# A deformable-convolution and expert layer: 21 of 72 sampling points on TensorE instead of 18, and the experts' biases added by one matmul

## The chip, the cores and the metric

The kernel runs on one core of a Trainium2 chip. The metric is the device time of one launch in microseconds (us), the median of three runs. All data is float32.

## The reference, cut to what matters

The program is a four-layer network on an image tensor of 4 x 64 x 64 pixels with 128 channels, 16,384 tokens. The change touches the last layer alone. Its two halves, with b = 4 images, G = 8 groups, 32 channels a group and K = 9 points a group, so 72 sampling points per token:

```
v = (x @ v_w + v_b).reshape(b, h, w, 8, 32)
deform = ((x @ qd_w + qd_b) + prior) * sigmoid(x @ qs_w + dscale) * 6.0   # x and y offset of each point
weights = x @ qw_w + qw_b                                                 # one weight for each point
samp = bilinear sample of v at (pixel + deform), zero outside the image
out = einsum('bhwgkc,bhwgk->bhwgc', samp, weights).reshape(b, h, w, 256) @ out_w + out_b

probs = softmax(tokens @ router_w.T)              # 8 experts, the best 2 kept, weights rescaled to sum 1
for e in range(8):
    h = gelu(tokens @ w1[e] + b1[e])
    y = h @ w2[e] + b2[e]
    out = out + combine[:, e:e+1] * y
```

Layer norms stand ahead of both halves and residual sums behind them.

## The kernel before, in words

The tokens are cut into 128 tiles of 128 tokens. The last layer first prepares two tables: the values of the first two groups, laid out as windows of 9 image columns, stay in SBUF (`window_table`, L3164; the `table` tile); the values of the other six groups go to DRAM as quads, the four neighbouring pixels of a sample side by side (`pixel_pairs`, L3221; `l3c_quads`).

Then comes one long loop in which the two halves of the layer run together. Each engine has a list of parts, and one pass through the list is a turn; four turns make a lap. A part carries a lag: a part with lag 1 works in turn n on tile n-1. The order of work on an engine is the order of its list, written out by hand (the calls of `skewed_turns`, L83 is its loop); between engines stand semaphore waits, one count for each named step (`need` waits, `did` counts).

**The gathered points.** 54 of the 72 points of a token lie in the six sparse groups. GpSimd (POOL) issues one indirect DMA for each point of a tile (L2829), nine to a group, into `l3c_taps`. There is one buffer for each group: the gathers of a group wait until VectorE has summed that group of the tile before. VectorE multiplies a group's four corners by their weights (L2934) and sums them (L2936); these two are the part `mixed(g)`.

**The windowed points.** The other 18 points go three at a time, a triple, over three engines. TensorE copies the three points' table rows across the partitions (`spread(m)`, L2781), ScalarE turns them into hat functions (`hat(m)`: four Abs, L2747, and a Relu, L2750), TensorE multiplies the hats with the windows (`sets(m)`, 24 matmul records, L2796) into three PSUM banks, and VectorE multiplies each bank by the weights along x (`wide(m)`, L2922). Every nine points a sum (L2926) closes a group. A set needs its bank back from the `wide` of the triple before; so TensorE can be one triple ahead of VectorE and no more.

**The other parts.** `query` (TensorE, L2770) and `points` (VectorE, L2844 to L2872) find where the samples lie; between two steps of `points` ScalarE takes a sigmoid (L2737), which stands in ScalarE's list behind `hat(2)`. `windows` (VectorE, L2882 to L2899) prepares the windowed points. `turned` and `out` bring the sampled values through the output weights, `added` adds them to the resident x.

**The experts** work on groups of four tiles, some turns later. Once a lap `normed` (L3101 to L3110) and `gates` (L3128 to L3145, a chain of small VectorE operations) find the two experts of each token and their gates; TensorE's part of it transposes the tokens (L3050) and multiplies by the router (L3054). In each turn two experts pass: `up` (L3062), a Gelu on ScalarE (L3036), `down` (L3072 and, for each of four tiles, a matmul L3073 that adds the expert's bias by picking a row of `b2` with a constant 8x128 selector), and `unit` on VectorE (L3153), which adds the gated result.

Of the kernel before, what the change touches and what calls it, by code (L numbers as in the profile page):

```python
# [5 lines left out]
F32 = mybir.dt.float32  # L6
BF16 = mybir.dt.bfloat16
I32 = mybir.dt.int32
ALU = mybir.AluOpType
# [5 lines left out]
P = 128  # L15
# [3 lines left out]
G = 4  # L19
# [2543 lines left out]
def layer3(nc, s, t):  # L2563
# [15 lines left out]
    assert SETS == 3 * TRIPLES and TRIPLES == SPARSE and SLABS * P == WINDOWS * H and WINDOW == 8  # L2579
# [4 lines left out]
    with ExitStack() as stack:  # L2584
# [16 lines left out]
        table = m.sbuf("l3c_table", [P, B, DENSE, SLABS, WIDE])  # L2601
# [11 lines left out]
        with ExitStack() as tables:  # L2613
# [10 lines left out]
            with nc.Block() as block:  # L2624
                @block.gpsimd
                def _(q):
                    q.iota(own_id[:], [[0, 1]], base=0, channel_multiplier=1).then_inc(ids_set, 1)
                    q.iota(rows_id[:], [[P // W, IMAGE_TILES]], base=0, channel_multiplier=0).then_inc(ids_set, 1)
                    q.iota(entry_id[:].rearrange("p (g k) -> p g k", g=SPARSE),
                           [[COLS, SPARSE], [0, K]], base=SPARSE * COLS + 1, channel_multiplier=0).then_inc(ids_set, 1)  # L2630
# [4 lines left out]
                def _(v):  # L2635
                    c = Chain(v, step)
                    v.memset(zeros[:], 0.0).then_inc(zeroed, 1)
                    v.wait_ge(ids_set, 5)
# [27 lines left out]
        window_table(nc, s, "l3w", v_w[:, 0:DENSE * CV], v_b[:, 0:DENSE * CV], table, DENSE, CV)  # L2666
# [3 lines left out]
        with ExitStack() as sampling:  # L2670
            ms = Memory(nc, sampling)
            moe = SampledExperts(s, ms, t)
            xp = ms.sbuf("l3c_xp", [C, 2, P])
            scales = ms.sbuf("l3c_scales", [P, 2, POINTS])
            place = ms.sbuf("l3c_place", [P, POINTS, 2])
# [3 lines left out]
            inside = moe.cut(P, 2 * FAR).rearrange("p (n a) -> p n a", a=2)  # L2679
# [7 lines left out]
            done = moe.cut(P, C)  # L2687
# [21 lines left out]
                            for n in ([f"spread{m + 1}"] if m + 1 < TRIPLES else []) + [f"set{3 * m + i}" for i in range(3)]])  # L2709
# [6 lines left out]
            mix = Steps(ms.sem("l3c_mix"), [n for m in range(TRIPLES) for n in [f"wide{3 * m + i}" for i in range(3)]  # L2716
                                            + ([f"dense{3 * m // K}"] if (3 * m + 3) % K == 0 else []) + [f"weighted{m}", f"summed{m}"]])
            add = Steps(ms.sem("l3c_add"), ["biased", "added"])

            with nc.Block() as block:  # L2720
# [11 lines left out]
                def _(a):  # L2732
# [6 lines left out]
                    def hat(m):  # L2739
                        def body(n, k):  # L2740
# [5 lines left out]
                            for j in range(SLABS):  # L2746
                                last = a.activation(hats[:, m % 2, j, :], ps_wide[:, 0:3 * P], ACT.Abs, bias=slab_row[:, j:j + 1])  # L2747
                            act_hat.did(last, f"apart{m}")
                            act_hat.need(a, f"apart{m}", n)
                            act_hat.did(a.activation(hats[:, m % 2, :, :], hats[:, m % 2, :, :], ACT.Relu, bias=1.0, scale=-1.0), f"hat{m}")  # L2750
                        return body

                    def turned(n, k):
# [3 lines left out]
                    gates, unit = moe.on_scalar(a)  # L2757
                    skewed_turns(a, TILES, [(1, hat(1)), (UNITS_LAG, unit(0)), (1, hat(2)), (0, query), (UNITS_LAG, unit(1)), (1, hat(3)),
                                            (1, hat(4)), (2, turned), (1, hat(5)), (GATES_LAG, gates), (0, hat(0))], unroll=G)

                @block.tensor
                def _(p):
# [22 lines left out]
                    def sets(m):  # L2785
                        def body(n, k):
                            act_hat.need(p, f"hat{m}", n)
                            for i in range(3):
# [5 lines left out]
                                for j in range(SLABS):  # L2794
                                    values = table[:, bass.ds(n // IMAGE_TILES, 1), number // K, j, :].rearrange("p b w -> p (b w)")
                                    last = p.matmul(ps_set[i][:, 0:WIDE], hats[:, m % 2, j, i * P:(i + 1) * P], values, start=(j == 0), stop=(j == SLABS - 1))  # L2796
# [3 lines left out]
                    def turned(n, k):  # L2800
                        mix.need(p, f"summed{TRIPLES - 1}", n)
# [11 lines left out]
                    gates, up, down = moe.on_tensor(p)  # L2813
                    skewed_turns(p, TILES, [(1, spread(1)), (1, sets(0)), (0, query), (UNITS_LAG, up(0)), (1, spread(2)), (1, sets(1)),
                                            (UNITS_LAG, down(0)), (UNITS_LAG, up(1)), (1, spread(3)), (1, sets(2)), (UNITS_LAG, down(1)),
                                            (1, spread(4)), (1, sets(3)), (2, turned), (1, spread(5)), (1, sets(4)), (2, out),
# [564 lines left out]
```

## Time and profile before

| | |
|---|---|
| median of three runs | 20047.38 us (20046.53 to 20071.61) |
| the profiled execution, its own time | 20075.92 us |
| its span, first to last instruction | 20073.9 us |
| first gather of the last layer issued / last one | at 11276.5 us / at 19931.8 us of the span |
| busy in the span | PE 13963.3, VectorE 10977.9, ScalarE 5484.1, POOL 9412.7 us |

Times are read as us from the start of the span. PE is TensorE, PEld its weight loads, DVE VectorE, ACT ScalarE.
### The profile page before, as it was taken

What the parts mean: (1) busy time and instruction counts of PE and PEld (TensorE: products, weight loads), DVE (VectorE), ACT (ScalarE), POOL (GpSimd) and SP (SyncE); (2) the same over time, 40 slices, a digit from 0 to 9 for tenths busy, and PEclk for the clock granted to TensorE, in tenths of its full rate; (3) what the DMA queues carried; (4) which work ended last, traced back from release to release, by engine and by line L of the source; (5) the groups of instructions that cost most, each with busy time, mean ns of one, the idle gap of its engine ahead of it and who ended that gap; (6) DMA issues with size and microseconds to landing.
All of it is one profiled execution on the core that took longest, in us unless ns stands there. A gap on an engine that the chain in (4) does not pass through costs nothing. (4 is left out here: it accounts for less than half of the span.)

```text
span 20073.9 us, 247210 instructions
## 1 busy us (share of the span) xinstructions
PE 13963.3 (70%) x66798; PEld 10581.1 (53%) x66799; DVE 10977.9 (55%) x24610; ACT 5484.1 (27%) x9357; POOL 9412.7 (47%) x9924
## 2 busy tenths in 40 slices
PE   0183284236588788888595578888888888888887
PEld 0182132122355588888463366666666666666665
DVE  9922233532777533333213467676767766667675
ACT  0010121223232211111122233333334333433332
POOL 0000403121100177777200477777777777777775
PEclk9555597558799655555695688888888888888887
DMA  0051011111000111111003422222222222222222
GB/s 25 17 67 46 31 50 50 27 46 52 16 12 11 16 8 8 8 8 8 5 0 71 82 54 54 54 54 54 54 54 54 54 54 54 54 54 54 54 54 55
DMA packets 974513, 795.44 MB, mean 40 GB/s; under 512 B 554271, under 2 KB 839247, under 8 KB 972365
## 3 DMA queue, kind: packets, MB, share of 16 engines
q0 software_dynamic: 315936, 525.94, 11.4%
q1 hardware_dynamic: 657390, 253.25, 6.0%
q8 instruction: 348, 5.70, 0.1%
q10 hardware_dynamic: 576, 8.39, 0.1%
q14 instruction: 263, 2.15, 0.0%
HBM read 619.52 MB, written 167.86 MB: 39 GB/s over the span
## 5 line engine op out<-in xcount | busy, mean ns | idle before, releaser
L2829 POOL DMA_INDIRECT l3c_taps<-l3c_quads,l3c_entry_at x6912 | 6548.8, 947 | 2122.5 <-issue 2062.8
L2796 PE MATMUL l3c_ps_set<-l3c_table,x_turned 128*128 (+1 forms) x18432 | 5216.1, 445 | 1022.8 <-DVE x_turned L2922 994.2
L2796 PEld LDWEIGHTS l3c_ps_set<-l3c_table,x_turned 128*128 128x128 f32 x18432 | 3812.1, 211 | 2212.5 <-DVE x_turned L2922 846.7
L2301 POOL DMA_INDIRECT l2m_taken<-l2f_table,l2m_source x2192 | 2073.6, 946 | 708.1 <-issue 703.8
L2747 ACT ACTIVATE x_turned<-l3c_ps_wide,l3c_slab_row 128x384 f32<-128x384 f32 x3072 | 1532.0, 582 | 2766.6 <-PE l3c_ps_wide L2781 2756.7
L2934 DVE TENSOR_TENSOR l3c_taps<-l3c_taps,l3c_ps_corner 128x1152 f32<-128x1152 f32 x768 | 1037.1, 1350 | 1793.7 <-DMA l3c_taps<-l3c_quads,l3c_entry_at 1793.3
L2936 DVE TENSOR_REDUCE x_turned<-l3c_taps 128x32 f32<-128x1152 f32 x768 | 1637.4, 2132 | 26.4
L2781 PE MATMUL l3c_ps_wide<-ident,x_turned 128*128 128x128 f32 x4608 | 765.1, 309 | 567.9 <-ACT x_turned L2747 557.3
L2750 ACT ACTIVATE x_turned<-x_turned 128x1536 f32<-128x1536 f32 x768 | 1140.0, 1484 | 24.3
L2922 DVE TENSOR_TENSOR x_turned<-l3c_ps_set,x_turned 128x288 f32<-128x288 f32 x2304 | 931.3, 451 | 379.5 <-PE l3c_ps_set L2796 326.4
L2781 PEld LDWEIGHTS l3c_ps_wide<-ident,x_turned 128*128 128x128 f32 x4608 | 686.4, 214 | 752.7 <-ACT x_turned L2747 581.8
L2393 PE MATMUL l2m_ps_dst<-l2f_at_dst,l2m_hot_t 128*128 x4400 | 979.7, 361 | 2.1 <-ACT l2m_hot_t L2370 2.0
L2393 PEld LDWEIGHTS l2m_ps_dst<-l2f_at_dst,l2m_hot_t 128*128 128x128 f32 x4400 | 971.8, 333 | 2.7 <-issue 2.6
L2401 PEld LDWEIGHTS l2m_ps_out<-l2m_message,l2m_hot 128*128 128x128 f32 x4384 | 969.0, 333 | 0.0
L2356 DVE TENSOR_TENSOR l2f_sums<-l2f_sums,l2m_ps_out 128x20 f32 x2184 | 382.1, 175 | 1038.0 <-DVE l2f_sums L2356 840.0
L2401 PE MATMUL l2m_ps_out<-l2m_message,l2m_hot 128*128 128x20 f32 x4384 | 942.9, 372 | 0.0
L2383 PE MATMUL l2m_ps_turn<-ident,l2m_hot 128*128 128x128 f32 x2200 | 540.9, 427 | 464.9 <-DVE l2m_hot L2323 464.9
L2079 DVE TENSOR_TENSOR x_turned<-x_turned 128x2048 f32<-128x2048 f32 (+1 forms) x442 | 744.9, 1737 | 6.1 <-ACT x_turned L2101 0.6
L2926 DVE TENSOR_REDUCE x_turned<-x_turned 128x32 f32<-128x2592 f32 x256 | 730.5, 2853 | 8.8
L2383 PEld LDWEIGHTS l2m_ps_turn<-ident,l2m_hot 128*128 128x128 f32 x2200 | 431.6, 224 | 490.1 <-issue 264.2
L1013 POOL DMA_INDIRECT l0r_row<-l_results,l0r_at x256 | 257.7, 1006 | 835.5 <-DVE l0r_at L1031 762.1
L2365 ACT ACTIVATE l2m_message<-l2m_shifted 128x32 f32<-128x32 f32 x274 | 63.0, 230 | 2136.4 <-DVE l2m_shifted L2337 2136.4
(647 smaller groups left out, 19553.2 us busy)
## 6 DMA issues: line engine op xcount, KB each, us to landing
l3c_taps<-l3c_quads,l3c_entry_at POOLq DMA_INDIRECT x6912, 2.5
l3c_quads<-l3c_two_rows SPq DMA_DIRECT2D x520, 96.0 KB, 2.4
l2m_taken<-l2f_table,l2m_source POOLq DMA_INDIRECT x2192, 2.6
s_mix<-in_L_conv_weights SPq DMA_DIRECT2D x64, 512.0 KB, 10.1
l_slots<-l0z_empty SPq DMA_DIRECT2D x1, 18432.0 KB, 66.5
l0e_row<-l_slots SPq DMA_DIRECT2D x72, 256.0 KB, 2.8
l_results<-l0e_result SPq DMA_DIRECT2D x72, 256.0 KB, 2.4
l_slots<-l1z_empty SPq DMA_DIRECT2D x1, 10240.0 KB, 37.6
```

Of the source, the lines that this page charges most:

```text
L2301: q.indirect_dma_start(taken[:, k, j, :], None, table, bass.IndirectOffsetOnAxis(ap=source[:, k, j:j + 1], axis=0)).then_inc(gathered[k], 16)
L2383: last = p.transpose(ps_turn[j // HALF][:, (j % HALF) * P:(j % HALF + 1) * P], hot[:, k, j, :], s.ident[:])
L2393: last = p.matmul(ps_dst[k][:, 2 * heads * j:2 * heads * (j + 1)], hot_t[:, k, j, :], at_dst[:, bass.ds(b, 1), :].rearrange("p b r -> p (b ...
L2401: last = p.matmul(ps_out[k][:, j * ROW:(j + 1) * ROW], hot[:, k, j, :], message[:, k, j, :], start=True, stop=True)
L2747: last = a.activation(hats[:, m % 2, j, :], ps_wide[:, 0:3 * P], ACT.Abs, bias=slab_row[:, j:j + 1])
L2750: act_hat.did(a.activation(hats[:, m % 2, :, :], hats[:, m % 2, :, :], ACT.Relu, bias=1.0, scale=-1.0), f"hat{m}")
L2781: last = p.matmul(ps_wide[:, i * P:(i + 1) * P], one, s.ident[:], start=True, stop=True)
L2796: last = p.matmul(ps_set[i][:, 0:WIDE], hats[:, m % 2, j, i * P:(i + 1) * P], values, start=(j == 0), stop=(j == SLABS - 1))
L2829: q.indirect_dma_start(taps[:, g, j - g * K, :], None, quads, bass.IndirectOffsetOnAxis(ap=entry_at[:, k, j:j + 1], axis=0)).then_inc(fetc ...
L2922: mix.did(v.tensor_tensor(prods[:, number % K, :, :], values, across, ALU.mult), f"wide{number}")
L2934: mix.did(v.tensor_tensor(pixels, pixels, over(weights, P, 4 * K, CV), ALU.mult), f"weighted{g}")
L2936: mix.did(v.tensor_reduce(sampled[:, k % 2, (DENSE + g) * CV:(DENSE + g + 1) * CV], pixels.rearrange("p q c -> p c q"), AX, ALU.add), f"su ...
```

## The change

Three of the nine points of the third group go from the gathers to the windows: 21 points are now windowed, in seven triples, and 51 gathered, six in the first gathered group and nine in each of the other five. The window table holds three groups instead of two; the quads are unchanged. A sum over the three extra points (`extra`) is added to what the gathered six gave (`joined`).

The experts' biases are no longer added in `down`. Once a lap the gates, 8 for each token, are transposed by TensorE (`tilted`), copied by ScalarE, and multiplied with `b2` (`bias`, four matmuls); VectorE adds the result to the sum's start. `tilted` stands first in the turn behind `gates`.

Several buffers move into the space that this leaves, and the lists of the engines are written anew.

```
-    DENSE, SPARSE = WINDOW_GROUPS, GROUPS_V - WINDOW_GROUPS
-    SETS, FAR = DENSE * K, SPARSE * K
-    TRIPLES, BANKS = SETS // 3, 3
+    SETS, BANKS = WINDOW_POINTS, 3
+    DENSE, TABLED, FAR = SETS // K, -(-SETS // K), POINTS - SETS
+    SPARSE, TRIPLES, SHARED = GROUPS_V - DENSE, SETS // 3, SETS % K
+    gathered = [slice(max(0, g * K - SHARED), (g + 1) * K - SHARED) for g in range(SPARSE)]
...
-        window_table(nc, s, "l3w", v_w[:, 0:DENSE * CV], v_b[:, 0:DENSE * CV], table, DENSE, CV)
+        window_table(nc, s, "l3w", v_w[:, 0:TABLED * CV], v_b[:, 0:TABLED * CV], table, TABLED, CV)
...
-            taps = ms.sbuf("l3c_taps", [P, SPARSE, K, 4 * CV])
+            in_turned = 3
+            first_taps = [moe.cut(P, (at.stop - at.start) * 4 * CV).rearrange("p (k c) -> p k c", c=4 * CV) for at in gathered[:in_turned]]
+            later_taps = ms.sbuf("l3c_taps", [P, SPARSE - in_turned, K, 4 * CV])
...
+                    skewed_turns(a, TILES, [(UNITS_LAG, tilted), (1, hat(1)), (UNITS_LAG, unit(0)), (1, hat(2)), (0, query), (UNITS_LAG, unit(1)),
+                                            (1, hat(3)), (1, hat(4)), (1, hat(5)), (2, turned), (1, hat(6)), (GATES_LAG, gates), (0, hat(0))], unroll=G)
...
+                            for j in range(gathered[g].start, gathered[g].stop):
+                                q.indirect_dma_start(taps[g][:, j - gathered[g].start, :], None, quads,
...
+                            elif number == SETS - 1:
+                                mix.need(v, f"wide{number}", n)
+                                mix.did(v.tensor_reduce(extra, prods[:, 0:SHARED, :, :].rearrange("p n c x -> p c n x"), AX_XY, ALU.add), "extra")
+                                mix.need(v, "extra", n)
+                                own = sampled[:, k % 2, DENSE * CV:(DENSE + 1) * CV]
+                                mix.did(v.tensor_tensor(own, own, extra, ALU.add), "joined")
...
-WINDOW, WINDOW_GROUPS = 8, 2
+WINDOW, WINDOW_POINTS = 8, 21
...
+        def tilted(n, k):
+            if k == 0:
+                group = n // G
+                vec.need(p, "gates", group)
+                for g in range(G):
+                    last = p.transpose(self.ps_up[0:E, g * P:(g + 1) * P], self.gates[:, g, :], self.s.ident[:])
+                pe.did(last, "tilted")
+
+        def bias(n, k):
+            if k == 0:
+                group = n // G
+                act.need(p, "tilted", group)
+                for g in range(G):
+                    last = p.matmul(self.ps_y[:, g * C:(g + 1) * C], self.gates_t[:, g * P:(g + 1) * P], self.b2, start=True, stop=True)
+                pe.did(last, "bias")
...
-                    p.matmul(tile, self.hidden[e % 2][:, g * P:(g + 1) * P], self.w2[:, e, :], start=True, stop=False)
-                    last = p.matmul(tile, self.pick[:, e, :], self.b2, start=False, stop=True)
+                    last = p.matmul(tile, self.hidden[e % 2][:, g * P:(g + 1) * P], self.w2[:, e, :], start=True, stop=True)
...
+        def bias(n, k):
+            if k == 0:
+                group = n // G
+                pe.need(v, "bias", group)
+                vec.did(v.tensor_tensor(self.normed, self.ps_y[:], self.normed, ALU.add), "bias")
+                vec.need(v, "bias", group)
```

On TensorE, at the turn boundary behind `gates` and through the first expert of the next turn, the order before was this (L3054 is the router's matmul, L2781 `spread`, L2796 `sets`, L2770 `query`, L3062 `up`, L3072 and L3073 the two matmuls of `down`):

```order
L3054 MATMUL l3e_ps_y<-x_turned 128x8 x4
L2781 MATMUL l3c_ps_wide<-ident,x_turned 128x128 x6
L2796 MATMUL l3c_ps_set<-l3c_table,x_turned 128x288 x12
L2770 MATMUL l3c_ps_back<-l3c_q_w,l3c_xp 128x288
L3062 MATMUL l3e_ps_up<-x_turned 128x512
L2781 MATMUL l3c_ps_wide<-ident,x_turned 128x128 x3
L2796 MATMUL l3c_ps_set<-l3c_table,x_turned 128x288 x12
L3072 MATMUL l3e_ps_y<-x_turned 128x128
L3073 MATMUL l3e_ps_y<-x_turned 128x128
```

The same place now (L3070 is the router's matmul, L2789 `spread`, L3078 `tilted`, L2804 `sets`, L2778 `query`, L3086 `bias`, L3094 `up`, L3104 `down`):

```order
L3070 MATMUL l3e_ps_y<-x_turned 128x8 x4
L2789 MATMUL l3c_ps_wide<-ident,x_turned 128x128 x3
L3078 MATMUL l3e_ps_up<-ident,x_turned 8x128 x4
L2789 MATMUL l3c_ps_wide<-ident,x_turned 128x128 x3
L2804 MATMUL l3c_ps_set<-l3c_table,x_turned 128x288 x12
L2778 MATMUL l3c_ps_back<-l3c_q_w,x_turned 128x288
L3086 MATMUL l3e_ps_y<-x_turned,l3e_gates_t 128x128 x4
L3094 MATMUL l3e_ps_up<-x_turned 128x512
L2789 MATMUL l3c_ps_wide<-ident,x_turned 128x128 x3
L2804 MATMUL l3c_ps_set<-l3c_table,x_turned 128x288 x12
L3104 MATMUL l3e_ps_y<-x_turned 128x128 x4
```

`tilted` has come between the two spreads at the boundary, `bias` between `query` and `up`, and each `down` has lost half of its matmuls.

On VectorE, from `wide(1)` (L2922) to `wide(2)` and the sum behind it, the order before was this (L3153 is `unit(0)`, L2934 and L2936 `mixed(1)`, L2882 and L2899 the first and the last of `windows`, L2926 the sum over nine points):

```order
L2922 TENSOR_TENSOR x_turned<-l3c_ps_set,x_turned 128x288 x3
L3153 SCALAR_TENSOR_TENSOR x_turned<-l3e_ps_y,x_turned 128x128 x4
L2934 TENSOR_TENSOR l3c_taps<-l3c_taps,l3c_ps_corner 128x1152
L2936 TENSOR_REDUCE x_turned<-l3c_taps 128x32
L2882 TENSOR_SCALAR x_turned<-l3c_place 128x36
...
L2899 TENSOR_TENSOR x_turned<-x_turned 128x162
L2922 TENSOR_TENSOR x_turned<-l3c_ps_set,x_turned 128x288 x3
L2926 TENSOR_REDUCE x_turned<-x_turned 128x32
```

The same stretch now (L2930 is `wide`, L3191 `unit(0)`, L2934 the sum over nine points, L2949 and L2951 `mixed(1)`, L2890 and L2907 the first and the last of `windows`):

```order
L2930 TENSOR_TENSOR x_turned<-l3c_ps_set,x_turned 128x288 x3
L3191 SCALAR_TENSOR_TENSOR x_turned<-l3e_ps_y,x_turned 128x128 x4
L2930 TENSOR_TENSOR x_turned<-l3c_ps_set,x_turned 128x288 x3
L2934 TENSOR_REDUCE x_turned<-x_turned 128x32
L2949 TENSOR_TENSOR x_turned<-x_turned,l3c_ps_corner 128x1152
L2951 TENSOR_REDUCE x_turned<-x_turned 128x32
L2890 TENSOR_SCALAR x_turned<-x_turned 128x42
...
L2907 TENSOR_TENSOR x_turned<-x_turned 128x189
```

`wide(2)` and its sum have moved ahead of `mixed(1)` and `windows`, so that these two now stand between `wide(2)` and `wide(3)`.

## Rows read from the trace of the kernel before

**Rows 1.** A stretch: busy us of PE, PEld, DVE, ACT, POOL; PEclk, DMA share, GB/s.

```profile
15000.00:16000.00 1000.00, 817.43 (x3357) 620.60 (x3356) 697.21 (x1319) 389.49 (x550) 756.67 (x799) 0.89 0.20 54
```

**Rows 2.** The gathers' line: ns min/median/max, first and last start; idle before them.

```profile
L2829 POOL DMA_INDIRECT l3c_taps<-l3c_quads,l3c_entry_at x6912: 943/947/1192, 11276.5 to 19931.8; - x198
...
  issue: 2062.8, 6765
```

**Rows 3.** Waits from 14000 to 16000 us: us in total, times, longest.

```profile
DVE l3c_taps L2934 <- DMA l3c_taps<-l3c_quads,l3c_entry_at: 401.1, 101, 6.8
PE l3c_ps_set L2796 <- DVE x_turned L2922: 230.9, 82, 7.1
```

**Rows 4.** TensorE's timeline through one tile: start, us, [idle before <-releaser].

```profile
15215.64 0.65 PE L2770 MATMUL l3c_ps_back<-l3c_q_w,l3c_xp 128*128 128x288 f32 x2
...
15223.47 0.39 PE L3072 MATMUL l3e_ps_y<-x_turned 128*128 128x128 f32 x2
...
15226.69 1.12 PE L3062 MATMUL l3e_ps_up<-x_turned 128*128 128x512 f32 x2
15227.65 0.83 PE L2781 MATMUL l3c_ps_wide<-ident,x_turned 128*128 128x128 f32 x6
15230.28 6.09 PE L2796 MATMUL l3c_ps_set<-l3c_table,x_turned 128*128 x24 [1.80 <-DVE x_turned L2922]
...
15253.53 0.61 PE L2810 MATMUL l3c_ps_back<-l3c_out_w,x_turned 128*128 128x128 f32 x4
15253.97 5.99 PE L2796 MATMUL l3c_ps_set<-l3c_table,x_turned 128*128 x24
15259.80 0.83 PE L2781 MATMUL l3c_ps_wide<-ident,x_turned 128*128 128x128 f32 x6
...
15264.63 6.08 PE L2796 MATMUL l3c_ps_set<-l3c_table,x_turned 128*128 x24 [0.91 <-ACT x_turned L2750]
15270.55 0.65 PE L2770 MATMUL l3c_ps_back<-l3c_q_w,l3c_xp 128*128 128x288 f32 x2
```

**Rows 5.** ScalarE's sigmoid in the same tile, from its timeline.

```profile
15222.75 0.26 ACT L2737 ACTIVATE l3c_scales<-l3c_scales 128x72 f32<-128x72 f32 x1
```

**Rows 6.** VectorE's timeline through the same tile.

```profile
15223.11 0.31 DVE L2849 SCALAR_TENSOR_TENSOR l3c_place<-l3c_place,l3c_scales 128x144 f32<-128x144 f32 x1 [3.02 <-ACT l3c_scales L2737]
...
15229.77 1.19 DVE L2922 TENSOR_TENSOR x_turned<-l3c_ps_set,x_turned 128x288 f32<-128x288 f32 x3
...
15235.34 0.17 DVE L2882 TENSOR_SCALAR x_turned<-l3c_place 128x36 f32<-128x36 f32 x1
...
15239.67 1.19 DVE L2922 TENSOR_TENSOR x_turned<-l3c_ps_set,x_turned 128x288 f32<-128x288 f32 x3
...
15243.67 1.34 DVE L2934 TENSOR_TENSOR l3c_taps<-l3c_taps,l3c_ps_corner 128x1152 f32<-128x1152 f32 x1
...
15247.10 1.18 DVE L2922 TENSOR_TENSOR x_turned<-l3c_ps_set,x_turned 128x288 f32<-128x288 f32 x3
```

**Rows 7.** VectorE's timeline: the first and the last of a lap's gates.

```profile
15203.81 0.18 DVE L3128 TENSOR_REDUCE x_turned<-l3e_ps_y 128x4 f32<-128x32 f32 x1
...
15209.22 0.19 DVE L3145 TENSOR_TENSOR x_turned<-x_turned 128x32 f32<-128x32 f32 x1
```

**Rows 8.** TensorE's timeline at the same turn boundary.

```profile
15206.46 1.65 PE L2781 MATMUL l3c_ps_wide<-ident,x_turned 128*128 128x128 f32 x6 [12.72 <-ACT x_turned L2747]
15208.21 7.59 PE L2796 MATMUL l3c_ps_set<-l3c_table,x_turned 128*128 x24
```

**Rows 9.** TensorE's sets behind long waits, first and last of 104.

```profile
11302.43 7.75 PE L2796 MATMUL l3c_ps_set<-l3c_table,x_turned 128*128 128x288 f32 x24 [3.84 <-DVE x_turned L2922]
...
19783.29 8.68 PE L2796 MATMUL l3c_ps_set<-l3c_table,x_turned 128*128 x24 [4.49 <-DVE x_turned L2922]
```

**Rows 10.** Engines and granted clock in 3 us behind such a wait, then the next 3.

```profile
15021.00:15024.00 3.00, 3.00 (x8) 2.08 (x8) 2.96 (x7) 0.00 (x0) 2.13 (x3) 0.57 0.17 44
15024.00:15027.00 3.00, 3.00 (x14) 2.33 (x13) 2.83 (x7) 0.00 (x0) 2.39 (x3) 1.00 0.24 66
```

**Rows 11.** The window table's matmuls: shapes xcount | busy us, mean ns.

```profile
L3201 PE MATMUL l3w_ps<-l3c_v_w,l3w_columns 128*128 128x64 f32 x288 | 61.7, 421 | 3.9 <-ACT l3w_columns L3188 3.9
```

**Rows 12.** The chain from 19920 us to the end, shares by line.

```profile
by line: PE l3e_ps_y L3072 20.4%; PE l3e_ps_y L3073 20.0%; PE l3e_ps_up L3062 11.6%; POOL l3c_taps L2829 6.1%; ACT x_turned L3036 4.5%; issue 2.9%; DVE x_turned L3153 2.2%; DMA l3c_taps<-l3c_quads,l3c_entry_at 1.6%; DVE x_turned L2936 1.3%;
```

More of the change, by code:

```diff
@@ L2746, in body @@
                             for j in range(SLABS):
-                                last = a.activation(hats[:, m % 2, j, :], ps_wide[:, 0:3 * P], ACT.Abs, bias=slab_row[:, j:j + 1])
+                                last = a.activation(hats[:, (k + m) % 2, j, :], ps_wide[:, 0:3 * P], ACT.Abs, bias=slab_row[:, j:j + 1])
                             act_hat.did(last, f"apart{m}")
                             act_hat.need(a, f"apart{m}", n)
-                            act_hat.did(a.activation(hats[:, m % 2, :, :], hats[:, m % 2, :, :], ACT.Relu, bias=1.0, scale=-1.0), f"hat{m}")
+                            act_hat.did(a.activation(hats[:, (k + m) % 2, :, :], hats[:, (k + m) % 2, :, :], ACT.Relu, bias=1.0, scale=-1.0), f"hat{m}")
                         return body
@@ L2811, in out @@
                         pe_out.did(last, "out")
[L2813 to L2816, printed above, removed]
-                                            (1, sets(5)), (GATES_LAG, gates), (0, spread(0))], unroll=G)
+                    gates, tilted, bias, up, down = moe.on_tensor(p)
+                    skewed_turns(p, TILES, [(UNITS_LAG, tilted), (1, spread(1)), (1, sets(0)), (0, query), (UNITS_LAG, bias), (UNITS_LAG, up(0)),
+                                            (1, spread(2)), (1, sets(1)), (UNITS_LAG, down(0)), (UNITS_LAG, up(1)), (1, spread(3)), (1, sets(2)),
+                                            (1, spread(4)), (1, sets(3)), (UNITS_LAG, down(1)), (1, spread(5)), (1, sets(4)), (2, turned),
+                                            (1, spread(6)), (1, sets(5)), (2, out), (1, sets(6)), (GATES_LAG, gates), (0, spread(0))], unroll=G)
                 @block.gpsimd
                 def _(q):
-                    moe.set_pick(q)
+                    moe.set_lanes(q)
                     def body(n, k):
@@ L3030, in gates @@
                 act.did(a.activation(self.probs, self.probs, ACT.Exp), "exped")
+        def tilted(n, k):
+            if k == 0:
+                group = n // G
+                pe.need(a, "tilted", group)
+                act.did(a.activation(self.gates_t, self.ps_up[0:self.E, :], ACT.Copy), "tilted")
         def unit(i):
@@ L3037, in unit @@
             return body
-        return gates, unit
+        return gates, tilted, unit
     def on_tensor(self, p):
         vec, act, pe, E = self.vec, self.act, self.pe, self.E
-        p.wait_ge(self.pick_set, 3)
         def gates(n, k):
@@ L3055, in gates, with tilted @@
                 pe.did(last, "logits")
+        def tilted(n, k):
+            if k == 0:
[11 more added lines that the diff above has]
+                pe.did(last, "bias")
         def up(i):
@@ L3159, in unit @@
             return body
-        return normed, gates, unit
+        return normed, gates, bias, unit
 def window_table(nc, s, tag, v_w, v_b, table, groups, channels):
```

98 lines of the change are left out of this document (49 added, 49 removed).

## The prediction

> **What bounds the kernel now.** I read the stretches first. In the long loop POOL is busy 76% of the time, TensorE 82%, VectorE 70% [rows 1]: by shares alone TensorE looks like the limit. The gathers' own line says otherwise. POOL issues 6912 of them between 11276.5 and 19931.8 us, one in 1.252 us, and its idle time before them is put down to issue, 0.30 us each, and to no other engine [rows 2]. So POOL runs flat out: 54 gathers make a tile of 67.6 us, and a lap of four tiles 270.5 us. The waits agree: VectorE waits for gathered data 401 us in 2000, 13.5 us a tile, and TensorE waits for VectorE 231 us in 2000 [rows 3]. The other three engines follow POOL.
>
> How long would they take if POOL did not hold them? That is the question on which this change turns, and one tile of each lap shows it. Behind the gates VectorE is late, the data are there, and the tile runs from one `query` to the next, 15215.64 to 15270.55, in 54.9 us [rows 4]. I call this the ring: TensorE, ScalarE and VectorE hand each triple round, and neither matmuls nor VectorE run ahead by more than one triple. The ring has 12.7 us to spare against POOL now.
>
> **What the change takes from POOL.** Three gathers a tile, 128 tiles, 1.252 us each: 481 us. POOL's tile becomes 51 x 1.252 = 63.9 us, its lap 255.5. This is gained only as far as the ring keeps below it.
>
> **What it does to the ring.** I walk through the free tile with the change in it; times are us after the start of `query`.
> - Until `wide(1)`. `down(0)` begins at 7.83 and takes 3.22 with the biases' matmuls [rows 4]; half of these go, so 1.6. `up` 0.96 and the third spread 0.7 follow, and TensorE is done at 11.1 instead of 12.7. But `sets(2)` cannot start before `wide(1)` has freed a bank. `wide(1)` starts at 14.13, which is 6.66 behind the step that waited 3.02 us for the sigmoid [rows 6]; the sigmoid ends at 7.37 [rows 5] because it stands behind `hat(2)`, and neither moves. `mixed(0)` gets a third shorter, some 1.1 us, and VectorE only waits longer for the sigmoid. So `sets(2)` still starts at 14.64 [rows 4] and TensorE's wait ahead of it grows from 1.80 to 3.5 us. What the biases gave back in this turn's first expert is lost in it.
> - From `sets(2)` to `sets(4)`. Sets take 5.9, `wide(2)` ends 0.7 behind them: 21.2. The sum and `mixed(1)` take 6.2 (15239.67 to 15247.10 less 1.2 for the `wide`), `windows` 4.33 [rows 6], with 21 points instead of 18 perhaps 0.1 more. So `wide(3)` starts at 31.8 and `sets(4)` at 32.3. TensorE meanwhile has a spread, `sets(3)`, `down(1)` and a spread, 8.9 us, and waits another 2.9.
> - From `sets(4)` to the next tile. Three triples follow each other on TensorE: 32.3 to 38.2, `turned` and a spread to 39.1, sets to 45.0, `out` to 45.4, sets to 51.3. From there to the next `query` the trace has 10.75 (15259.80 to 15270.55: spread, Abs, spread, Relu, sets) [rows 4]. Sum 62.0.
>
> So a whole triple, 7.1 us, comes on top of 54.9, and the bias matmuls taken away hide none of it: both pieces fall into TensorE's waits for VectorE.
>
> **The slow restarts.** What TensorE does behind such a wait is in the trace. Of 104 sets that ran behind a wait of 3 us or more, all took 7.48 us or longer, on average 8.3 [rows 9], against 6.0 without. In the 3 us at 15021, behind a wait of 4.8 us, the granted clock is 0.57, the lower level of 1.2 GHz for most of it; in the next 3 us it is 1.00, 2.4 GHz [rows 10]. The 1.80 us wait of the free tile costs nothing: its sets take 6.09 [rows 4]. So the wait of 3.5 us costs 2.3. The one of 2.9 us lies between: 0 by the free tile's row, 2.3 by the rows behind long waits; I take 1.3. At the turn boundary the free tile had no loss; I add 0.5. A tile of the ring: 62.0 + 4.1 = 66.1 us.
>
> The Trainium skill, "TensorE: Matmul & The Clock Gate", section "Loop structure matters more than you think", holds that a VectorE copy of the result out of PSUM between output tiles doesn't break PE warmth. By that rule the 4.1 us would be 0 and the ring's tile 62.0; the 104 rows, whose waits are waits for VectorE to clear a bank, speak against it here.
>
> **Once a lap.** Before, TensorE went on at the boundary while VectorE still worked on the gates: gates 15203.81 to 15209.41, sets from 15208.21, next `query` at 15215.64, 11.8 us behind the gates' start [rows 4, 7, 8]. Now `tilted` waits for the last gate and `spread(1)` and `sets(0)` are queued behind it: 5.6 for the gates, 1.2 for four transposes at the lower clock (bounds 0.6 and 1.7, half of and all of the spread's 1.65), 1.75 and 7.4 for spread and sets [rows 8]: 16.0 us. The gates begin at 60 in the walk: `sets(5)` ends at 45.0, `normed` delays `wide(5)` to 46, then 1.2 for it, 2.8 for the sum, 3.4 for `mixed(4)`, 0.7 for `added`, 1.2 for `wide(6)`, 1.3 for the two new steps (a third of the sum over nine points, and a small add), 3.4 for `mixed(5)`. That tile ends at 76.0, and with the two slow restarts at 79.6. In the turn behind it the four `bias` matmuls (1.6, like those taken from `down`) push `up`, `hat(2)` and so the sigmoid: 1.6 more. A lap of the ring: 3 x 66.1 + 79.6 + 1.6 = 279.5 us. That is above POOL's new 255.5 and above the 270.5 of today: VectorE becomes so late that POOL waits for it.
>
> **The sum.** 30 laps with experts: + 9.0 each, + 270. The first two laps have none and a shorter ring: between 15 less each (POOL's gain) and nothing, I take 10: - 20. At the end TensorE drains the last experts: the biases' matmuls hold 20.0% of the last 154 us of the chain [rows 12], 31 us, which go; `tilted`, `bias` and their copies of the last group add about 5: - 26. The window table's 288 matmuls take 214 ns each [rows 11] and get half as many columns again: between nothing and 31 us, I take 13. VectorE's third part of that table runs beside them; without that cover 32 more operations of 0.3 us would be 10. Together + 237. The profiled execution's own time is 20075.9, 28.5 above the median of the runs, so 20313 on its scale and **20285 us** as a median.
>
> **The rivals.**
> - POOL stays the bound. For it: VectorE still has 13.5 us of waits a tile, and sums of busy time leave every engine under 63.9. Against it: the walk, in which TensorE and VectorE wait for each other in turn. Price: 481 - 26 + 13: 19553.
> - The ring decides, but its restarts cost nothing: the lap is 3 x 62.0 + 76.0 + 1.6 = 263.6, 6.9 less than now. For it: the free tile has no slow sets at all. 30 x 6.9 and 20 + 13 more: 19807. This is the way in which it comes out faster by one mechanism, in the wait ahead of `sets(2)`; it decides if that wait stays under about 2 us.
> - A middle: only the wait ahead of `sets(2)` costs its 2.3, four times a lap: 272.8. 30 x 2.3 - 33: 20083.
>
> **How the numbers follow.** The forecast 0.50, with its own range 20110 to 20450 (5 us a lap either way); POOL stays the bound 0.17; the ring without restarts 0.20; the middle 0.13. Less than 0.2%, 40 us, I hold for no difference that can be measured. Faster: 0.20 + 0.17 and a little of the middle, 0.38. Same: 0.07, all of the middle. Slower: 0.55. The range 19740 to 20440 leaves out the first rival and the upper edge.
>
> **What would show it.** POOL's waits: if the ring decides, the gathers' line has idle time ended by VectorE, several us a tile, where it has none now, and VectorE's waits for gathers vanish. Then `query` to `query` is 66 and once a lap 80; the wait of `sets(2)` is 3.5 us with sets over 7.5 behind it; the sigmoid's wait is 4 in every tile, not in one of four. I am wrong if gathers still follow each other at 1.25 us without a gap.

## The result and the profile after

The changed kernel takes 20347.53 us (median; 20341.41 to 20354.39) beside 20049.65 us of the kernel before on the same chip: a ratio of 1.0146 [1.0129, 1.0164]. It is slower by 298 us; 237 were forecast, with a range that ends at 20440. The profiled execution of after has a span of 20352.7 us, 278.8 more than that of before.

The chain of the end, by engine, in the page of before and then of after:

```profile
POOL 24%; issue 10%; DVE 5%; PE 3%; DMA 1%; ACT 0%; DVEq 0%; POOLq 0%; SPq 0%; ACTq 0%
```

```profile
PE 24%; DVE 10%; issue 6%; ACT 4%; DVEq 0%; ACTq 0%; SPq 0%; DMA 0%
```

POOL, which held 24% of that chain before, is no longer in it. The gathers' line of after (count, ns min/median/max, first and last start; then the idle time of POOL ahead of gathers, us and times, by what ended it) answers to [rows 2]:

```profile
L2837 POOL DMA_INDIRECT l3c_taps<-l3c_quads,l3c_entry_at x3456: 941/947/1054, 11281.7 to 20230.5; - x192
L2837 POOL DMA_INDIRECT x_turned<-l3c_quads,l3c_entry_at x3072: 939/947/1082, 11251.6 to 20196.7; - x192
...
  issue: 1870.8, 6136
  DVE x_turned L2951: 647.6, 150
  DVE x_turned L2880: 243.7, 59
  DVE x_turned L2930: 46.3, 152
...
who waited for it (us, times):
```

A gather still takes 0.947 us with 0.30 us of issue ahead of it, but POOL now also stands idle for VectorE, 891 us by the rows of L2951 and L2880, and nobody waits for a gather. (The row of L2930 is gaps of 0.3 us, no longer than those of issue. The view of before has such gaps too, 39.0 us in 128, where the prediction read that no other engine ended any.) The waits from 14000 to 16000 us of after (total, times, longest), beside [rows 3]:

```profile
DVE x_turned L2930 <- PE l3c_ps_set L2804: 403.7, 261, 4.8
PE l3c_ps_set L2804 <- DVE x_turned L2930: 219.1, 64, 4.2
POOL x_turned L2837 <- DVE x_turned L2951: 158.6, 29, 8.6
DVE x_turned L2857 <- ACT x_turned L2745: 109.1, 28, 4.1
```

VectorE's wait for gathered data, 401 us before, is gone; its wait for the sets of TensorE is 404 us, where it was 72; and TensorE waits as long as before for VectorE. The two hold each other up, and POOL follows.

Where the 278.8 us are is read from the first and the last gather, as starts and ends of the loop. The loop starts 24.9 us earlier (11251.6 against 11276.5), its gathers take 8978.9 us against 8655.3, 323.6 more, and from the last gather to the end of the span are 122.2 us against 142.1, 19.9 less. So the whole loss, and 45 us more, is in the loop. From `query` to `query` the tiles of a lap are 67.64, 68.41, 68.31 and 78.94 us from the fifth lap on, each within 0.2 us of the lap before: 283.3, where POOL's lap was 270.5.

One tile of such a lap, the one at whose end the gates stand, in TensorE's timeline of after (start, us, [idle before <-releaser]), beside [rows 4]:

```profile
15249.44 0.65 PE L2778 MATMUL l3c_ps_back<-l3c_q_w,x_turned 128*128 128x288 f32 x2
...
15257.28 1.05 PE L3104 MATMUL l3e_ps_y<-x_turned 128*128 128x128 f32 x8
15258.17 1.02 PE L3094 MATMUL l3e_ps_up<-x_turned 128*128 128x512 f32 x2
...
15263.71 8.64 PE L2804 MATMUL l3c_ps_set<-l3c_table,x_turned 128*128 x24 [3.85 <-DVE x_turned L2930]
...
15283.90 8.79 PE L2804 MATMUL l3c_ps_set<-l3c_table,x_turned 128*128 x24 [3.50 <-DVE x_turned L2930]
...
15319.52 1.01 PE L3078 MATMUL l3e_ps_up<-ident,x_turned 128*8 128x128 f32 x4 [9.81 <-DVE x_turned L3176]
...
15328.38 0.65 PE L2778 MATMUL l3c_ps_back<-l3c_q_w,x_turned 128*128 128x288 f32 x2
15328.96 1.15 PE L3086 MATMUL l3e_ps_y<-x_turned,l3e_gates_t 8*128 8x128 f32 x8
```

`down` is now 0.89 us long, `sets(2)` stands behind a wait of 3.85 us and `sets(4)` behind one of 3.50, and both take 8.6 to 8.8 instead of 6.0. What the clock does behind such a wait (engines' busy time, then the granted clock, in stretches of 3 us behind the start of another `sets(2)`, two tiles earlier, at 15127.20 and behind a wait of 4.07 us), beside [rows 10]:

```profile
15127.00:15130.00 3.00, 2.80 (x6) 2.08 (x7) 1.91 (x7) 0.00 (x0) 2.14 (x3) 0.50 0.14 44
15130.00:15133.00 3.00, 3.00 (x9) 2.13 (x8) 0.46 (x1) 0.00 (x0) 2.39 (x3) 0.60 0.24 66
15133.00:15136.00 3.00, 3.00 (x16) 2.42 (x14) 0.59 (x2) 0.00 (x0) 2.09 (x3) 1.00 0.15 44
```

For its first 5 us the set is granted mostly 1.2 GHz, the lower level (0.50, then 0.60), and 2.4 GHz (1.00) for its last 3.

### The profile page after: what moved, and what is told of

Read it like the earlier page. It is cut to its first block and busy times, and to the rows that moved or that the text cites. A ratio compares the mean times of both kernels' runs of the same rounds, so it can differ in the third digit from the quotient of the medians.

```text
span 20352.7 us, 253884 instructions
## 1 busy us (share of the span) xinstructions
PE 14248.2 (70%) x68974; PEld 10913.1 (54%) x68975; DVE 11205.5 (55%) x25314; ACT 5949.5 (29%) x10029; POOL 9037.7 (44%) x9539
## 5 line engine op out<-in xcount | busy, mean ns | idle before, releaser
L2804 PE MATMUL l3c_ps_set<-l3c_table,x_turned 128*128 (+1 forms) x21504 | 6161.2, 449 | 1050.9 <-DVE x_turned L2930 971.8
L2804 PEld LDWEIGHTS l3c_ps_set<-l3c_table,x_turned 128*128 128x128 f32 x21504 | 4499.7, 213 | 2435.8 <-DVE x_turned L2930 911.6
L2837 POOL DMA_INDIRECT l3c_taps<-l3c_quads,l3c_entry_at x3456 | 3270.1, 946 | 1053.7 <-issue 990.3
L2837 POOL DMA_INDIRECT x_turned<-l3c_quads,l3c_entry_at x3072 | 2908.2, 947 | 1764.2 <-issue 880.5
L2755 ACT ACTIVATE x_turned<-l3c_ps_wide,l3c_slab_row 128x384 f32<-128x384 f32 x3584 | 1787.2, 581 | 2725.9 <-PE l3c_ps_wide L2789 2712.3
L2930 DVE TENSOR_TENSOR x_turned<-l3c_ps_set,x_turned 128x288 f32<-128x288 f32 x2688 | 1146.5, 453 | 1876.5 <-PE l3c_ps_set L2804 1832.3
L2758 ACT ACTIVATE x_turned<-x_turned 128x1536 f32<-128x1536 f32 x896 | 1329.0, 1483 | 28.3
L2789 PEld LDWEIGHTS l3c_ps_wide<-ident,x_turned 128*128 128x128 f32 x5376 | 730.0, 196 | 383.6 <-ACT x_turned L2755 227.8
L2789 PE MATMUL l3c_ps_wide<-ident,x_turned 128*128 128x128 f32 x5376 | 779.8, 282 | 219.3 <-ACT x_turned L2755 209.2
L2951 DVE TENSOR_REDUCE x_turned<-l3c_taps 128x32 f32<-128x1152 f32 x384 | 826.3, 2152 | 13.1
L2951 DVE TENSOR_REDUCE x_turned<-x_turned 128x32 f32<-128x1152 f32 (+1 forms) x384 | 736.8, 1919 | 13.1
L2934 DVE TENSOR_REDUCE x_turned<-x_turned 128x32 f32<-128x2592 f32 x256 | 730.4, 2853 | 8.9
```

Source lines behind the costliest of these rows:

```text
L2755: last = a.activation(hats[:, (k + m) % 2, j, :], ps_wide[:, 0:3 * P], ACT.Abs, bias=slab_row[:, j:j + 1])
L2758: act_hat.did(a.activation(hats[:, (k + m) % 2, :, :], hats[:, (k + m) % 2, :, :], ACT.Relu, bias=1.0, scale=-1.0), f"hat{m}")
L2789: last = p.matmul(ps_wide[:, i * P:(i + 1) * P], one, s.ident[:], start=True, stop=True)
L2804: last = p.matmul(ps_set[i][:, 0:WIDE], hats[:, (k + m) % 2, j, i * P:(i + 1) * P], values, start=(j == 0), stop=(j == SLABS - 1))
L2837: q.indirect_dma_start(taps[g][:, j - gathered[g].start, :], None, quads, bass.IndirectOffsetOnAxis(ap=entry_at[:, k, j:j + 1], axis=0)).t ...
L2930: mix.did(v.tensor_tensor(prods[:, number % K, :, :], values, across, ALU.mult), f"wide{number}")
```

## Experiments

The theory: the ring of TensorE, ScalarE and VectorE sets the time of after, it is long because `sets(2)` and `sets(4)` each stand behind a wait for VectorE, and the slow clock behind these waits makes it longer than the walk of the prediction. Rivals: POOL or its transfers still count; the new steps at the turn boundary are what costs; the clock is a companion, not a cause. A difference between two kernels is taken from their ratios to the kernel before, times 20050 us, since the median of before lay between 20050 and 20084 us in the rounds of these runs.

**The ring without gathers, after and before.** Each group gets one gather instead of nine (or six), so most sampled values are left out. (POOL clears the buffers once ahead of the loop, and VectorE waits for one gather a group; these lines are left out here.)

```diff
-for j in range(gathered[g].start, gathered[g].stop):
+for j in range(gathered[g].start, gathered[g].start + 1):
```

> The changed kernel with one gather a group instead of six or nine (the other taps stay zero: the gathered points' values are left out), everything else as it is. POOL then has 6 gathers of 1.25 us a tile, 7.5 us, and cannot hold anyone. Ring theory: the three other engines set the lap already, so it stays at 283 us and the time within 0.3% of the changed kernel. Rival, that gathers and POOL's own waits still carry a part of the lap (POOL's 255 us and some loss where the two meet): the lap falls by 10 us or more, the time by 300 us or more.

> The kernel before with one gather a group instead of nine (values of the other gathered points left out). Ring theory: the lap falls from 270.5 us to the ring's own length, four tiles like the free one of 55 us with some 10 us for the boundary behind the gates, 230 to 245 us; the time to about 18900 to 19250. Rival, that 18 windowed points already fill the other engines and POOL was only level with them: the lap stays above 262 us.

Measured, one run each: 20338.03 us for after, 18713.37 for before. POOL's idle time ahead of gathers in the one of after:

```profile
  DVE x_turned L2955: 4927.1, 523
  DVE x_turned L2884: 2472.7, 128
  DVE x_turned L2934: 763.3, 104
  issue: 64.3, 13
```

With POOL idle nearly all the time, after is no faster than with all its gathers; its lap is 283.3 us again. So POOL and its transfers set nothing in the settled laps of after. Before without POOL goes in laps of 228.7 us (54.9, 64.8, 54.4 and 54.6): the free tile of [rows 4], 54.9 us, was indeed the ring that stood under POOL. Lap and time came out below what was expected (230 to 245 us, 18900 to 19250); nine of ten of its sets take 6.0 to 6.1 us, as at full clock. The change has lengthened the ring by 54.6 us a lap, 13.6 a tile, where one more triple at full clock is 7.1.

**The sigmoid earlier.** In ScalarE's list `query` (the sigmoid) and `hat(2)` change places in after, nothing else.

```diff
-(UNITS_LAG, unit(0)), (1, hat(2)), (0, query), (UNITS_LAG, unit(1)),
+(UNITS_LAG, unit(0)), (0, query), (1, hat(2)), (UNITS_LAG, unit(1)),
```

> The changed kernel with the sigmoid ahead of hat(2) in ScalarE's list, nothing else. Ring theory: the sigmoid ends at about 4 us behind query instead of 7.4, wide(1) starts at about 10.6, the wait ahead of sets(2) falls from 3.8 to under 1 us and its slow restart goes too: 5 to 6 us a tile, lap 283 to about 261, time about 19700, below the kernel before. Boundary theory (the once-a-lap wait for the gates is what made it slower): no change of the tiles, lap 283. If the ring gets below POOL's 255.5, that is the floor, 19500.

Measured: 19578.84 us, ratio 0.9762 [0.9745, 0.9778], 770 us faster than after. ScalarE's timeline in after and then in this kernel, and TensorE's `sets(2)` and `sets(4)` in this one:

```profile
15115.01 2.00 ACT L2755 ACTIVATE x_turned<-l3c_ps_wide,l3c_slab_row 128x384 f32<-128x384 f32 x4
15117.03 1.48 ACT L2758 ACTIVATE x_turned<-x_turned 128x1536 f32<-128x1536 f32 x1
15118.53 1.28 ACT L2745 ACT_TABLE_LOAD   x1
15119.83 0.26 ACT L2745 ACTIVATE x_turned<-x_turned 128x72 f32<-128x72 f32 x1
```

```profile
15131.33 1.28 ACT L2745 ACT_TABLE_LOAD   x1
15132.62 0.26 ACT L2745 ACTIVATE x_turned<-x_turned 128x72 f32<-128x72 f32 x1
15132.79 1.98 ACT L2755 ACTIVATE x_turned<-l3c_ps_wide,l3c_slab_row 128x384 f32<-128x384 f32 x4
```

```profile
15140.02 6.09 PE L2804 MATMUL l3c_ps_set<-l3c_table,x_turned 128*128 x24 [0.52 <-DVE x_turned L2930]
...
15157.69 7.78 PE L2804 MATMUL l3c_ps_set<-l3c_table,x_turned 128*128 x24 [3.53 <-DVE x_turned L2930]
```

In after the sigmoid ends 7.4 us behind `query` (15112.72); here it ends 3.8 us behind it (15129.08). VectorE's wait for it falls from 109.1 to 13.8 us in 2000, `sets(2)` waits 0.5 us and runs in 6.09. The wait ahead of `sets(4)` stays at 3.5 us, but the lap is 256 to 259 us, next to POOL's 255.5. The time is 120 us below the 19700 expected. The wait that the prediction put on this sigmoid is worth more than the whole loss of 298 us.

**`tilted` later.** On TensorE `tilted` goes from the first place in the turn behind `sets(0)`, on ScalarE behind `hat(1)`.

```diff
-(UNITS_LAG, tilted), (1, spread(1)), (1, sets(0)), (0, query),
+(1, spread(1)), (1, sets(0)), (UNITS_LAG, tilted), (0, query),
```

> The changed kernel with tilted behind sets(0) on TensorE and behind hat(1) on ScalarE, so that spread(1) and sets(0) no longer stand behind the last gate; nothing else. Ring theory: only the boundary tile gets shorter, by the 4 us that sets(0) had before its gates were done, less some 1 us for tilted itself; lap 283 to about 279, time about 20230, still slower than before. Boundary theory: lap back to 270 or less, time at or under 20050.

Measured: 20356.03 us, ratio 1.0151 [1.0134, 1.0168], no gain: a miss of this expectation. The boundary tile does get shorter, 76.1 us against 78.9, but the tile behind it takes 70.5 against 67.6. Its `sets(2)` and `sets(4)` in this kernel, and then in after:

```profile
15342.08 9.06 PE L2804 MATMUL l3c_ps_set<-l3c_table,x_turned 128*128 x24 [3.84 <-DVE x_turned L2930]
...
15362.67 9.01 PE L2804 MATMUL l3c_ps_set<-l3c_table,x_turned 128*128 x24 [3.47 <-DVE x_turned L2930]
```

```profile
15343.85 7.78 PE L2804 MATMUL l3c_ps_set<-l3c_table,x_turned 128*128 x24 [3.77 <-DVE x_turned L2930]
...
15363.14 7.78 PE L2804 MATMUL l3c_ps_set<-l3c_table,x_turned 128*128 x24 [3.46 <-DVE x_turned L2930]
```

The same waits, to 0.1 us, and each set 1.25 us longer: 2.5 of the 2.8 us come back as a clock that rises later: it is 0.50 from 15342 to 15348 us here, in after from 15344 to 15347 and 0.93 in the 3 us behind. That is where the gain went; why the clock rises later there isn't shown.

**The waits filled.** 12 matmuls that nobody reads stand ahead of `spread(3)` and of `spread(5)`, where TensorE would wait.

```diff
-(1, spread(3)), (1, sets(2)),
+(1, keep_busy(2)), (1, spread(3)), (1, sets(2)),
...
-(1, spread(5)), (1, sets(4)), (2, turned),
+(1, keep_busy(4)), (1, spread(5)), (1, sets(4)), (2, turned),
```

> The changed kernel with 12 matmuls of 128 columns, whose result nobody reads, ahead of spread(3) and of spread(5), where TensorE waits 3.8 and 3.5 us for VectorE. No wait of another engine gets shorter by it. Clock theory: TensorE stays at 2.4 GHz, the sets behind take 6 us instead of 7.8 to 8.8, 4 us a tile: lap 283 to about 267 to 270, time about 19850 to 19950. Rival, that those sets are slow for another reason (banks given back late): the sets stay above 7.5 us and the lap at 283 or above.

Measured: 19805.07 us, ratio 0.9876 [0.986, 0.9893], 541 us faster than after with 24 more matmuls a tile. TensorE's timeline (L2812 are the unread ones):

```profile
15166.85 2.84 PE L2812 MATMUL l3c_ps_wide<-ident 128*128 128x128 f32 x24
15171.76 6.09 PE L2804 MATMUL l3c_ps_set<-l3c_table,x_turned 128*128 x24 [1.39 <-DVE x_turned L2937]
...
15185.06 2.84 PE L2812 MATMUL l3c_ps_wide<-ident 128*128 128x128 f32 x24
15189.58 6.09 PE L2804 MATMUL l3c_ps_set<-l3c_table,x_turned 128*128 x24 [1.01 <-DVE x_turned L2937]
```

`sets(2)` starts no earlier behind its filled wait (14.5 us behind `query`, as in after), and both sets take 6.09 us; the granted clock through both is 1.00. The time is 45 us below the range expected. The clock is a cause, then: holding it up at these two sets gives 541 us, while the early sigmoid, which takes away wait and slow clock at `sets(2)` alone, gives 770.

**Both orders.** The early sigmoid and the later `tilted` together; ScalarE's list, as the one in which both meet:

```diff
-(UNITS_LAG, tilted), (1, hat(1)), (UNITS_LAG, unit(0)), (1, hat(2)), (0, query),
+(1, hat(1)), (UNITS_LAG, tilted), (UNITS_LAG, unit(0)), (0, query), (1, hat(2)),
```

> The changed kernel with the early sigmoid and the late tilted together. Ring theory: both savings, lap about 261 less 4, 257, next to POOL's 255.5: time 19550 to 19620. Rival, that the two overlap because the boundary tile is late anyway: same as the early sigmoid alone, about 19700.

Measured: 19529.2 us, ratio 0.9735 [0.9718, 0.9751], the fastest version here, ahead of both kernels and 21 us below the range expected. The gathers' line:

```profile
L2837 POOL DMA_INDIRECT l3c_taps<-l3c_quads,l3c_entry_at x3456: 940/944/1380, 11283.3 to 19411.0; - x192
L2837 POOL DMA_INDIRECT x_turned<-l3c_quads,l3c_entry_at x3072: 940/944/1142, 11253.3 to 19377.3; - x192
...
  issue: 1937.2, 6357
  DVE x_turned L2930: 26.8, 88
```

POOL is flat out again: the gathers take 8157.7 us, 63.7 for a tile of 51, and the first rival's time, 19553, is reached and passed by 24 us. The page's chain names TensorE with 23% here, and with 24% in after; the idle time at the gathers' line tells the two kernels apart. The later `tilted`, worth nothing in after, is worth some 50 us here, with `sets(2)` no longer behind a long wait; the intervals of this ratio and of the early sigmoid's just touch.

**Each half of the change by itself.** The kernel before with only the biases' new way, and the kernel after with the biases' matmuls left in `down` as before (and without `tilted` and `bias`).

The first is the kernel before with, in `down`, on TensorE and VectorE (and `tilted` at the head of TensorE's and ScalarE's lists):

```diff
-p.matmul(tile, self.hidden[e % 2][:, g * P:(g + 1) * P], self.w2[:, e, :], start=True, stop=False)
-last = p.matmul(tile, self.pick[:, e, :], self.b2, start=False, stop=True)
+last = p.matmul(tile, self.hidden[e % 2][:, g * P:(g + 1) * P], self.w2[:, e, :], start=True, stop=True)
...
+    last = p.matmul(self.ps_y[:, g * C:(g + 1) * C], self.gates_t[:, g * P:(g + 1) * P], self.b2, start=True, stop=True)
...
+    vec.did(v.tensor_tensor(self.normed, self.ps_y[:], self.normed, ALU.add), "bias")
```

The second is the kernel after with these lines undone.

> The kernel before, 18 windowed points and 54 gathers, with only the experts' biases added once by the matmul with the turned gates. Ring theory: POOL stays the bound with 270.5 us a lap, the ring has room, so only the drain at the end gains: 20 to 25 us, about 20025. Rival, that the tilted wait at the boundary reaches the end: slower by 30 to 130 us (1 to 4 us a lap).

> The changed kernel with each expert's bias still added by its own matmuls, so 21 points alone (the selector lies in a buffer of its own). Ring theory: the matmuls of down fall into TensorE's waits ahead of sets(2) and sets(4), which shrink by 2.3 us each and may lose their slow restart; the boundary is free of tilted: lap 265 to 275, faster than the changed kernel by 250 us or more, so taking the bias matmuls away made things worse. Rival, that they cost TensorE their 6.6 us a tile as its busy time says: lap 300 or more, time above 20800.

Measured: 20013.9 us, ratio 0.9976 [0.9967, 0.9986], and 19941.79 us, ratio 0.9943 [0.9927, 0.996]. Each half makes the kernel faster; together they make it slower. The first gains 48 us, twice what was expected, and most of it at the end: 97.0 us from the last gather to the end instead of 142.1, while POOL's loop hides the rest. With the 21 points, the biases' new way costs 407 us: matmuls taken out of `down`, and `tilted` and `bias` put in at the boundary. `down` and the sets behind it with these matmuls in place (L3088 are theirs, eight records of the sixteen of a `down`):

```profile
15145.23 0.38 PE L3087 MATMUL l3e_ps_y<-x_turned 128*128 128x128 f32 x2
15145.55 0.48 PE L3088 MATMUL l3e_ps_y<-x_turned,l3e_pick 8*128 8x128 f32 x2
...
15151.93 6.09 PE L2804 MATMUL l3c_ps_set<-l3c_table,x_turned 128*128 x24 [1.68 <-DVE x_turned L2930]
...
15169.53 7.78 PE L2804 MATMUL l3c_ps_set<-l3c_table,x_turned 128*128 x24 [1.04 <-DVE x_turned L2930]
```

`sets(2)` starts 14.5 us behind `query` here too, but TensorE has worked until 1.7 us ahead of it. What it does in the time is of no use to the ring, except that the clock stays up.

**Is it the time on TensorE, or the new steps at the boundary?** After, with an unread matmul ahead of each `down` matmul, so that `down` has as many matmuls as with the biases.

```diff
+    p.matmul(tile, self.s.ident[:], self.s.ident[:], start=True, stop=True)
     last = p.matmul(tile, self.hidden[e % 2][:, g * P:(g + 1) * P], self.w2[:, e, :], start=True, stop=True)
```

> The kernel after, with one matmul of an identity, read by nobody, put ahead of each of the 32 down matmuls of a group; what it writes is overwritten by the matmul behind it. TensorE gets back the time that the biases' matmuls took, and nothing else of the change is undone: tilted and bias stay. Theory (the biases' matmuls had been time in which TensorE was not waiting, so that sets(2) and sets(4) stood behind shorter waits and ran at the higher clock more often): 19950 to 20100 us, faster than the kernel after by at least 250, with the sets' waits of 3 to 4.5 us mostly gone. Rival (the two new steps at the turn boundary, tilted and bias, are what cost the 406 us against the kernel with 21 points alone): 20340 to 20480 us, no faster than the kernel after, the added matmuls at best hidden in waits.

Measured: 20108.36 us, ratio 1.0012 [1.0003, 1.0022]: 269 us faster than after, two thirds of the 407. In us the median lies 8 above the theory's range, with the kernel before 35 us above its first median; the rival, that the new steps cost all of the 407, is out. That the waits ahead of the sets would be mostly gone was a miss. Two of its sets:

```profile
15096.06 6.09 PE L2804 MATMUL l3c_ps_set<-l3c_table,x_turned 128*128 x24 [3.21 <-DVE x_turned L2930]
...
15113.83 7.78 PE L2804 MATMUL l3c_ps_set<-l3c_table,x_turned 128*128 x24 [2.73 <-DVE x_turned L2930]
```

The longer wait is followed by a set at full speed, the shorter by a slow one. So the length of a wait alone does not tell which set is slow. `down` is 1.78 us here, against 0.89 in after and 3.22 with the biases' matmuls. What is left between this kernel and the one with the 21 points alone is, from `query` to `query` and on average over 27 laps, 6.6 us a lap: 76.2 against 73.4 us in the boundary tile, 67.6 against 65.6 in the one behind it, which holds `bias`, and 1.7 us in the other two together. So most of it lies in the two tiles that hold the new steps; how much the shorter filling does in these two was not told apart.

**The window table by itself.** The kernel before with 96 columns in the table's 288 matmuls; VectorE reads the first 64.

> The kernel before with one part of the change alone: the window table's 288 matmuls have 96 columns instead of 64; VectorE reads the first 64 as before. Theory (in the kernel after this line took 38.0 us where it took 61.7 before, because the granted clock was the higher one there): the line takes 38 to 42 us and the long loop starts some 24 us earlier; the median is 15 to 30 us below the kernel before, a ratio near 0.999. Rival (columns cost in proportion, and the earlier start in the kernel after has another cause): the line takes 62 to 93 us and the kernel is 0 to 31 us slower.

Measured: 20062.24 us beside 20084.48, ratio 0.9988 [0.9979, 0.9997]. The line in this kernel (shapes, count | busy us, mean ns | idle time ahead), and its stretch (busy time of the engines, then the granted clock):

```profile
L3202 PE MATMUL l3w_ps<-l3c_v_w,l3w_columns 128*128 128x96 f32 x288 | 38.5, 295 | 5.8 <-ACT l3w_columns L3188 4.5 <-ACT l3w_columns L3190 1.3
```

```profile
10748.00:10787.00 39.00, 37.04 (x280) 35.25 (x280) 14.27 (x60) 33.68 (x34) 0.00 (x0) 0.91 0.00 1
```

And the same stretch of before, with 64 columns, beside [rows 11]:

```profile
10740.00:10800.00 60.00, 60.00 (x283) 60.00 (x283) 14.27 (x60) 34.02 (x34) 0.00 (x0) 0.50 0.00 1
```

Half as many columns again make the line 23 us shorter: the granted clock is 0.91 there and was 0.50. From the first of these matmuls to the first gather are 515.4 us, against 536.9 in before and 514.6 in after. So the theory holds, and 22 of the 24.9 us by which the loop of after starts earlier are this; in the other 2.6 the table itself begins earlier. (Here it begins 8.0 us later than in before, and the loop starts only 13.4 earlier.)

## Why the prediction came out as it did

The way of it was as predicted: the ring, longer than POOL's new lap by two waits for VectorE and the lower clock behind them. The price of that clock was put too low, and the start of the loop had the wrong sign.

- **POOL's 481 us are gained only if the ring stays below POOL.** It didn't, and POOL's waits for VectorE, the vanished waits for gathers, and the gatherless run show it.
- **The walk to `sets(2)`.** Predicted: a start 14.64 us behind `query`, because the sigmoid stands behind `hat(2)`; measured 14.3 to 14.5 in the three tiles without `bias`, and moving the sigmoid alone takes it to 10.8. The wait ahead was sized at 3.5 and is 3.85 to 4.11 in these, because half of `down` was taken for the biases' share: 1.6 us should have been left, 0.89 are. Eight matmuls that were half 8 rows deep took 3.22 us, eight of full depth take 1.78.
- **The wait ahead of `sets(4)`.** 2.9 predicted, 3.47 to 3.65 measured, from the same term (`down(1)`).
- **The slow restarts, the term that failed in size.** I put 4.1 us on a tile: 2.3 behind `sets(2)`, 1.3 behind `sets(4)`, 0.5 at the turn. Measured in the tile at 15181.13 (next spread or `query` less the start): 8.37, 8.50 and 7.34 us against 5.9, so 2.5, 2.6 and 1.4, together 6.5. The last of the three stands behind waits for ScalarE, of 2.2 and 0.8 us, and not for VectorE. Tiles of 66.1 were forecast and 68.3 to 68.4 came. The rule behind the term, that a wait's length tells its price, is not one: counted from 14000 to 17000 us, 34 sets behind waits of 3.0 to 3.5 us for VectorE took 6.53 on average in the kernel with unread matmuls in `down`, and 25 behind waits under 1 us for VectorE took 7.40 in the one that keeps the biases' matmuls. (The sets behind waits of 3 us or more in before, 104 in the prediction, are 114; their mean is 8.3 all the same.)
- **The boundary.** 79.6 predicted, 78.9 measured, from two misses that offset each other: the gates begin 64.7 us behind `query` instead of 63.6, and `tilted`, the spread and the sets behind them take 8.9 instead of 10.4. The tile behind it 67.7 and 67.6. The lap: 279.5 against 283.3.
- **First laps, end, table.** Over 28 laps from the fifth on, 12.8 us each above POOL's old lap are 358; the loop is 323.6 longer, so its first laps and its last gathers give 35 back, not 20. The end gives 20, not 26. The table was given + 13 and the loop starts 24.9 earlier: that step has the wrong sign, since durations were scaled by columns at one clock while the row's own clock was 0.50. The sum: loop + 324 instead of + 250, start - 25 instead of + 13, end - 20 instead of - 26. That 237 came so near the 279 of the profiled executions is in part luck: the loop was forecast 74 us too short, and its start 38 us too late, which hid half of it.
- **"The bias matmuls taken away hide none of it".** Too mild: their new way costs 407 us with 21 points, and unread matmuls put back into `down` give 269 of them back. The second rival's condition, a wait ahead of `sets(2)` under some 2 us, is met by keeping them (1.5 to 2.0 us), and that kernel is faster than before.

In the Trainium skill, "TensorE: Matmul & The Clock Gate", section "Loop structure matters more than you think", a VectorE copy out of PSUM leaves TensorE warm in a loop whose next matmuls follow immediately. The prediction held its rows of slow sets against that sentence. But those sets, like the ones here, first wait for VectorE; here the 3 us behind such a wait are granted 0.50, and unread matmuls in the wait save 541 us. So these rows show another kind of loop and do not speak against the sentence. The Trainium skill, "TensorE: Matmul & The Clock Gate", section "A second HAM failure mode: psum-queue depth-cycling", tells of a kernel that cycles through PSUM banks, whose short idle times between groups of matmuls make the clock swing between its two levels, at a price paid at each restart. The stretches from 15127 us on, 0.50, 0.60 and 1.00, agree with it.

## What to carry to other kernels

Before moving work off the engine that sets the time, find a stretch of the trace in which that engine is late or absent, and walk the others through it with the new work in: its spare time, 12.7 us a tile here, is all the room that the moved work has, and waits that it had hidden come out, here with the lower clock behind them. Then look at what each of the new waits hangs on: here a sigmoid one place too late in ScalarE's list cost 770 us, and putting it right made the same change 2.4% faster than before. Work taken away from TensorE in front of a wait is no gain, and was a loss here.

## What the runs showed of the hardware beyond that

- Wider matmuls of the window table took less time, 275 ns at the median with 96 columns against 421 with 64, the granted clock 0.91 to 0.94 against 0.50, though TensorE was busy in all 60 us of the slower stretch.
- At a granted clock of 1.00, a 128x128 `down` matmul that alternates with one of 8 rows into the same bank costs 0.42 us, and so does the other; where all are of full depth, each costs 0.22. Whether the depth or the summing in the bank does it wasn't tried.
- After, the same without gathers, and the one with `tilted` later all settle at laps of 283.3 us. In the last a gain of 2.8 us in one tile came back as 2.8 in the next. Why they settle at one length stays open.
